# A feed-forward pipe with one step less between its stages, in a macaron transformer layer

## The chip, the cores and the metric

The kernel runs on one core of a Trainium2 chip. Its engines work side by side, each through a queue of its own in order: TensorE (PE, with its weight loads PEld) multiplies and transposes, VectorE (DVE) and ScalarE (ACT) work on elements, GpSimd (POOL) on elements and across partitions, SyncE (SP) issues transfers. They wait for one another by semaphores. The metric is the time of one execution on the device in microseconds (us), median of three runs.

## The reference

The input x is 8 x 512 x 128 in fp32. The layer is half a feed-forward, attention, and half a feed-forward with the same weights again:

```python
x = x + 0.5 * ffn(layernorm(x))
x = x + attn(layernorm(x))
x = x + 0.5 * ffn(layernorm(x))
# ffn: three blocks, weights dequantised from 4 bits, with a low-rank part
for blk in range(3):
    y = qlora_linear(h, weights 2*blk)
    y = layernorm(y) * gamma + beta
    y = gelu(y)
    h = qlora_linear(y, weights 2*blk + 1) + h
```

Attention has 16 heads of rank 64.

## The kernel before

Tokens lie in tiles of 128, four tiles to a batch, eight batches. Each feed-forward phase (`ffn(0)` before the attention, `ffn(1)` after it) cuts its work into units of two batches: four units to a block, three blocks, 12 units (`STEPS`). A unit i passes through these stages, each on a fixed engine:

- `lin1(f, i)`, TensorE: the first map, for each of the two batches a matmul that adds the bias (line 899) and four for the tiles (line 902), into the PSUM bank of the batch.
- `squares(f, i)`, ScalarE: squares with their sums, for the variance (line 441).
- `seed(f, i)`, VectorE: variance and a first guess of its inverse root, two tiny operations (lines 694, 695).
- `newton(f, i)`, GpSimd: three Newton steps, 12 tiny operations (lines 333 to 336).
- `z_scaled(f, i)`, VectorE: the bank times the inverse root, to SBUF (line 703, one operation for each batch).
- `turn_z(f, i)`, TensorE: transposes z back into the bank (line 912).
- `gelu(f, i)`, ScalarE: Gelu with gamma and beta (line 449).
- `lin2(f, i)`, TensorE: the second map (line 919).
- `step_h(f, i, c)`, VectorE: adds the result to the state hT (line 710). The first map of unit i + 4, the same two batches in the next block, reads that state.

The order in each engine's queue is written out by a loop over steps, one loop for each engine. In step i, before the change, TensorE has lin1 of unit i, lin2 of unit i - 3 and the turn of unit i - 2; VectorE has step_h of unit i - 3, the seed of unit i and z_scaled of unit i - 1; ScalarE has the Gelu of unit i - 3 and the squares of unit i; GpSimd has the Newton steps of unit i. With 12 units that makes 15 steps.

Around the loops: `pre` turns the normalised input into hT (line 872; in step 1 for the second half of the batches), and `post` turns the state back at the end (also line 872) for `step_x`, which adds half of it to x (line 719). `post` of the first half stands ahead of lin2 of the last unit. In the second phase the stores of x follow step_x.

The first phase carries other work in the same queues. GpSimd folds the attention's output weights (`fold_last`, line 342) behind the first four Newtons and runs an all-reduce over partitions behind the sixth (line 355). VectorE takes maxima of the attention weights in steps 2, 3 and 5 (`weight_maxima`; the one of step 5, line 619, releases the all-reduce) and the scales that follow from it in step 7 (`weight_scales`, from line 626 on). ScalarE splits the weights into halves in steps 7 to 11 (`weight_halves`, from line 458 on), and in step 7 that waits for the scales.

VectorE's operations in seed are chained: `link` makes the second wait for the first. The waits that matter below:

```python
dve.wait_ge(sq_ready, at(f, i, 1))             # seed(f, i)
pool.wait_ge(seed_ready, f * STEPS + i + 1)    # newton(f, i)
dve.wait_ge(rstd_ready, f * STEPS + i + 1)     # z_scaled(f, i)
pe.wait_ge(z_full, at(f, i, c))                # turn_z(f, i)
act.wait_ge(z_turned, at(f, i, c))             # gelu(f, i)
pe.wait_ge(gl_ready, at(f, i, c))              # lin2(f, i)
dve.wait_ge(lin2_done, at(f, i, c))            # step_h(f, i, c)
```

Of the kernel before, what the change touches and what calls it, by code (L numbers as in the profile page):

```python
# [22 lines left out]
def macaron(nc, x_d, q_d, k_d, vo_d, qw_d, sc_d, bias_d, la_d, lb_d, gam_d, bet_d, out_d):  # L23
# [14 lines left out]
    STEPS = NB * UNITS  # L38
# [8 lines left out]
    with ctx:  # L47
# [167 lines left out]
        def unit_batches(i):  # L215
            return [(c, 2 * (i % UNITS) + c) for c in range(2)]

        def at(f, i, c):

            return (f * STEPS + i) * 2 + c + 1  # L220
# [191 lines left out]
        def _(act):  # L412
# [8 lines left out]
            def pre(f, s):  # L421
                for c in range(SG):
                    b = s * SG + c
                    act.wait_ge(pre_t, f * B + b + 1)
                    nc.scalar.activation(hT[:, b, :], bank[b], ACT.Copy).then_inc(h0_ready, 1)

            def norm_apply(u, s, batches=range(SG // 2, SG)):

                act.wait_ge(moments_ready, u + 1)
                for c in batches:  # L430
                    for t in range(c * TT, (c + 1) * TT):
                        ins = nc.scalar.activation(xhat[:, s * GT + t, :], x[:, s * GT + t, :], ACT.Identity,
                                                   scale=rstd[:, s, t:t + 1], bias=shift[:, s, t:t + 1])
                    ins.then_inc(xhat_a, 1)

            def squares(f, i):
                for c, b in unit_batches(i):
                    act.wait_ge(lin1_done, at(f, i, c))
                    for t in range(TT):
                        cols = slice(t * D, (t + 1) * D)  # L440
                        ins = nc.scalar.activation(work_b[:, b, cols], bank[b][:, cols], ACT.Square,
                                                   accum_out=sumsq[:, i % UNITS, c * TT + t:c * TT + t + 1])
                    ins.then_inc(sq_ready, 1)

            def gelu(f, i):
                n = i // UNITS
                for c, b in unit_batches(i):
                    act.wait_ge(z_turned, at(f, i, c))
                    nc.scalar.activation(work_a[:, b, :], bank[b], ACT.Gelu, scale=gam[:, n:n + 1],
                                         bias=bet[:, n:n + 1]).then_inc(gl_ready, 1)  # L450
# [23 lines left out]
            def halves_tokens(u, b):  # L474
                wait_xhat(act, u, b % SG)
                tiles = slice(b * TT, (b + 1) * TT)
                nc.scalar.activation(xn_hi[:, tiles, 0:D - 1], xhat[:, tiles, 0:D - 1], ACT.Copy).then_inc(xnh_ready, 1)

            def halves_turned(b, src):
                act.wait_ge(xn_t, b + 1)  # L480
                nc.scalar.activation(xt_hi[:, b, :], src, ACT.Copy).then_inc(xth_ready, 1)

            def ffn(f):
                if f == 0:
                    norm_apply(0, 0)
                pre(f, 0)
                if f == 0:
                    act.wait_ge(bias_clear, 1)
                    act.wait_ge(bias_turned, 1)
                    rows = ps[0:3, SG + 3, 0:NB * D].rearrange("p (n d) -> p n d", n=NB)  # L490
                    nc.scalar.activation(bias_rows[0:3, :, :], rows, ACT.Copy).then_inc(bias_ready, 1)
                for i in range(STEPS + 3):
                    if i >= 3:
                        gelu(f, i - 3)
                    if i < STEPS:
                        squares(f, i)
                    if i == 1:
                        norm_apply(4 * f + 1, 1)
                        pre(f, 1)
                    if f == 0:  # L500
                        weight_halves(i)
                if f == 0:
                    norm_apply(2, 0)
                    for b in range(SG):
                        halves_turned(b, bank[b])
                    for b in range(SG):
                        halves_tokens(2, b)
# [87 lines left out]
        def _(dve):  # L595
# [49 lines left out]
            def norm_means(s):  # L645
                for t in range(GT):
                    ins = nc.vector.bn_aggr(mv[:, s, t, :], stats[:, t, :])
                link(dve, ins)
# [49 lines left out]
            def z_scaled(f, i):  # L698
                dve.wait_ge(rstd_ready, f * STEPS + i + 1)
                for c, b in unit_batches(i):  # L700
                    tiles = "p (t d) -> p t d"
                    scale = u_rstd[:, i % UNITS, c * TT:(c + 1) * TT].rearrange("p (t a) -> p t a", a=1)
                    nc.vector.tensor_tensor(work_b[:, b, :].rearrange(tiles, d=D), bank[b].rearrange(tiles, d=D),
                                            scale.to_broadcast([128, TT, D]), ALU.mult).then_inc(z_full, 1)

            def step_h(f, i, c):

                n, b = i // UNITS, 2 * (i % UNITS) + c
                dve.wait_ge(lin2_done, at(f, i, c))
                nc.vector.scalar_tensor_tensor(hT[:, b, :], bank[b], bias[:, 2 * n + 1:2 * n + 2], hT[:, b, :],  # L710
                                               ALU.add, ALU.add).then_inc(h_ready, 1)
# [14 lines left out]
            def ffn(f):  # L726
                if f:
                    norm_stats([B - 1])
                else:
                    norm_stats(range(SG, B), loaded=True)  # L730
                norm_means(1)
                norm_sigmas(1)
                norm_apply(1)
                for i in range(STEPS + 3):
                    if i >= 3 and i < STEPS + 2:
                        step_h(f, i - 3, 0)
                        step_h(f, i - 3, 1)
                    if i < STEPS:
                        seed(f, i)
                    if 1 <= i <= STEPS:  # L740
                        z_scaled(f, i - 1)
                    if f == 0 and i in (2, 3):
                        weight_maxima(i - 2)
                    if f == 0 and i == 5:
                        weight_maxima(2)
                    if f == 0 and i == 7:
                        weight_scales()
                step_x(f, 0)
                if f == 0:
                    dve.wait_ge(x1_ready, SG)  # L750
                    norm_stats(range(SG))
                    norm_means(0)
                    norm_sigmas(0)
                    norm_apply(0)
                step_h(f, STEPS - 1, 0)
                step_h(f, STEPS - 1, 1)
                step_x(f, 1)
                if f == 0:
                    for b in range(SG):
                        split(b, bank[b])  # L760
# [99 lines left out]
        def _(pe):  # L860
# [45 lines left out]
            def turn_z(f, i):  # L906

                for c, b in unit_batches(i):
                    pe.wait_ge(z_full, at(f, i, c))
                    for t in range(TT):  # L910
                        cols = slice(t * 128, (t + 1) * 128)
                        ins = nc.tensor.transpose(bank[b][:, cols], work_b[:, b, cols], ident[:, :])
                    ins.then_inc(z_turned, 1)

            def lin2(f, i):
                n = i // UNITS
                for c, b in unit_batches(i):
                    pe.wait_ge(gl_ready, at(f, i, c))
                    nc.tensor.matmul(bank[b], wt[:, 2 * n + 1, :], work_a[:, b, :], start=True,  # L919
                                     stop=True).then_inc(lin2_done, 1)  # L920
# [10 lines left out]
            def ffn(f):  # L931
                if f == 0:
                    pre(0, 0)
                    turn_bias()
                    pe.wait_ge(prep_v, 1)
                    pe.wait_ge(bias_ready, 1)
                for i in range(STEPS + 3):
                    if i < STEPS:
                        lin1(f, i)
                    if i == 1:  # L940
                        pre(f, 1)
                    if i >= 3:
                        if i == STEPS + 2:
                            post(f, 0)
                        lin2(f, i - 3)
                    if 2 <= i < STEPS + 2:
                        turn_z(f, i - 2)
                if f == 0:
                    for b in range(SG):
                        turn_xn(2, b, bank[b])  # L950
                post(f, 1)
# [180 lines left out]
```

## Time and profile before

| what | value |
| --- | --- |
| three runs, us | 1061.88, 1062.44, 1064.54 (median 1062.44) |
| profiled execution, us | 1065.14 |
| its span, first to last instruction, us | 1063.3 |
| mean granted clock of TensorE | 0.967 of full speed |
| TensorE busy | 992.4 us, 93% of the span |
| VectorE busy | 806.0 us, 76% |
| ScalarE busy | 802.3 us, 75% |
| GpSimd busy | 785.8 us, 74% |

Busy times and all rows come from the one profiled execution, the runs are timed without a profile. "Granted clock" is the share of its full clock of 2.4 GHz that TensorE was given; 0.50 is 1.2 GHz. In a row of the timeline stand the start, the time from the first start to the last end of the instructions merged in it, the engine, the line of the kernel, the operation, what it writes and reads, the shape and the count; in square brackets the idle time of the engine just before, and what ended it. DVE, ACT, POOL and PE are the engines' names there.

### The profile page before, as it was taken

The page shows a single profiled execution, that of the slowest core. Times are in us where ns is not written, and L with a number is a line of the kernel's source. Part 1 is how long each engine was busy: PE and PEld are TensorE (multiplying, and loading weights), DVE is VectorE, ACT ScalarE, POOL GpSimd, SP SyncE. Part 2 cuts the span into 40 slices and gives each one's busy share as a digit, 9 for nine tenths or more (in the row PEclk, how much of TensorE's full clock was granted, in tenths as well). Part 3 has the DMA queues.
Part 4 walks back from the last instruction along what each step waited for, and adds up shares of the span by engine and source line. Part 5 has one row for each costly group of instructions (what it writes and reads, how often), then busy time and mean ns, then how long its engine had stood idle before and what let it go on. Part 6 is the DMA issues. An engine that isn't in the chain of part 4 may idle for free.

```text
span 1063.3 us, 21754 instructions
## 1 busy us (share of the span) xinstructions
PE 992.4 (93%) x6145; PEld 515.5 (48%) x6145; DVE 806.0 (76%) x1335; ACT 802.3 (75%) x1294; POOL 785.8 (74%) x707
## 2 busy tenths in 40 slices
PE   4858578999999999999999999999999999997897
PEld 4736324444444444444444444444444444443775
DVE  7635887777777777777777777777777777778566
ACT  3847358788888888878888888788888888876874
POOL 3625237888888888888888888888888888887442
PEclk9978769999999999999999999999999999998899
DMA  9000021222222222222222222222222222220002
GB/s 235 2 0 1 20 70 41 64 62 62 63 63 62 59 59 59 59 59 59 59 59 59 62 62 64 63 62 62 63 63 62 59 59 59 59 60 1 1 2 80
DMA packets 71675, 59.02 MB, mean 56 GB/s; under 512 B 11168, under 2 KB 70560, under 8 KB 71648
## 3 DMA queue, kind: packets, MB, share of 16 engines
q1 hardware_dynamic: 71392, 58.31, 22.4%
q10 hardware_dynamic: 256, 0.39, 0.2%
q8 instruction: 12, 0.20, 0.1%
q14 instruction: 15, 0.12, 0.0%
HBM read 6.23 MB, written 2.10 MB: 8 GB/s over the span
## 4 chain that ended last, share of the span: by engine, by line
PE 84%; DVE 8%; ACT 3%; POOL 2%; issue 2%; DMA 1%; SPq 0%; DVEq 0%; POOLq 0%; ACTq 0%
PE ps L996 11%; PE ps L986 10%; PE ps L998 10%; PE ps L997 10%; PE ps L987 10%; PE ps L973 6%; PE ps L1009 3%; PE ps L965 3%; PE ps L1008 3%; PE ps L919 3%; PE ps L1010 3%; PE ps L967 3%; PE ps L966 3%; PE ps L902 2%; PE ps L979 1%
## 5 line engine op out<-in xcount | busy, mean ns | idle before, releaser
L375 POOL TENSOR_TENSOR p_lo<-work_b,p_hi 128x1024 f16<-128x1024 f32 x256 | 539.8, 2131 | 149.3 <-ACT p_hi L527 149.3
L780 DVE TENSOR_REDUCE mcol<-ps 128x2 f16<-128x1024 f32 x256 | 301.8, 1224 | 40.6 <-PE ps L973 40.5
L522 ACT ACTIVATE work_b<-ps,exp_scale 128x1024 f32<-128x1024 f32 x256 | 271.4, 1111 | 37.7 <-PE ps L987 37.4
L527 ACT ACTIVATE p_hi<-work_b 128x1024 f16<-128x1024 f32 x256 | 255.9, 1054 | 0.0
L986 PE MATMUL ps<-head_ops 128*128 128x512 f16 x512 | 195.3, 381 | 3.1 <-DVE mcol L780 1.7
L996 PE MATMUL ps<-p_hi,xn_hi 128*128 128x512 f16 x512 | 195.7, 382 | 0.0
L987 PE MATMUL ps<-head_ops 128*128 128x512 f16 x512 | 195.2, 381 | 0.0
L997 PE MATMUL ps<-p_hi,xn_lo 128*128 128x512 f16 x512 | 194.9, 381 | 0.0
L998 PE MATMUL ps<-p_lo,xn_hi 128*128 128x512 f16 x512 | 194.8, 380 | 0.0
L381 POOL TENSOR_TENSOR x<-x,o_sb 128x512 f32 (+1 forms) x128 | 163.1, 1274 | 10.4 <-DVE o_sb L799 10.4
L532 ACT ACTIVATE y_hi<-ps 128x512 f16<-128x512 f32 x128 | 76.5, 597 | 116.4 <-PE ps L998 116.2
L786 DVE CAST head_ops<-ps 64x1024 f16<-64x1024 f32 x64 | 78.6, 1227 | 37.2 <-PE ps L979 37.2
L1008 PE MATMUL ps<-vo_hi,y_hi 128*128 (+1 forms) x512 | 98.5, 222 | 6.9 <-DVE y_lo L790 6.9
L790 DVE TENSOR_TENSOR y_lo<-ps,y_hi 128x512 f16<-128x512 f32 x128 | 88.5, 691 | 14.6 <-ACT y_hi L532 8.8
L1009 PE MATMUL ps<-vo_lo,y_hi 128*128 (+1 forms) x512 | 94.4, 222 | 0.0
L1010 PE MATMUL ps<-vo_hi,y_lo 128*128 (+1 forms) x512 | 93.9, 221 | 0.0
L799 DVE TENSOR_TENSOR o_sb<-ps,rinv 128x512 f32<-128x512 f32 x128 | 88.4, 691 | 7.0
L986 PEld LDWEIGHTS ps<-head_ops 128*128 128x128 f16 x512 | 50.2, 98 | 73.6 <-DVE mcol L780 15.5
L973 PE MATMUL ps<-pair_ops 64*128 64x512 f16 x512 | 79.7, 387 | 5.1 <-ACT work_b L522 2.6
L795 DVE RECIPROCAL rinv<-ps 128x4 f32<-128x4 f32 x128 | 23.3, 182 | 76.7 <-PE ps L1010 74.7
L996 PEld LDWEIGHTS ps<-p_hi,xn_hi 128*128 (+1 forms) x512 | 50.2, 98 | 64.3 <-issue 27.1
L998 PEld LDWEIGHTS ps<-p_lo,xn_hi 128*128 (+1 forms) x512 | 50.3, 98 | 61.1 <-issue 1.1
(113 smaller groups left out, 1397.2 us busy)
## 6 DMA issues: line engine op xcount, KB each, us to landing
head_ops<-pair_ops SPq DMA_DIRECT2D x512, 64.0 KB, 2.0
head_ops<-pair_ops SPq DMA_DIRECT2D x128, 128.0 KB, 2.4
x<-x_dram SPq DMA_DIRECT2D x8, 256.0 KB, 6.4
out<-x SPq DMA_DIRECT2D x8, 256.0 KB, 3.0
vo_last<-wvo_dram SPq DMA_DIRECT2D x1, 1024.0 KB, 13.5
qk<-wq_dram SPq DMA_DIRECT2D x1, 512.0 KB, 5.3
qk<-wk_dram SPq DMA_DIRECT2D x1, 512.0 KB, 6.2
scl<-scales_dram ACTq DMA_DIRECT2D x8, 48.0 KB, 4.9
```

The lines of the kernel that those rows point to most:

```text
L375: pool.tensor_tensor(p_lo[:, par, rows, :], p32[:, par, rows, :], p_hi[:, par, rows, :], ALU.subtract).then_inc(plo_done, 1)
L381: pool.tensor_tensor(rows, rows, o_sb[:, par, :, :], ALU.add).then_inc(x_added, 1)
L522: nc.scalar.activation(p32[:, par, 2 * a:2 * a + 2, :], s_ps[a], ACT.Exp, scale=exp_scale[:, 0:1]).then_inc(exp_done, 1)
L527: nc.scalar.activation(p_hi[:, par, 2 * a:2 * a + 2, :], p32[:, par, 2 * a:2 * a + 2, :], ACT.Copy).then_inc(phi_done, 1)
L780: nc.vector.tensor_reduce(mcol[:, par, t, M_ROWS], s_ps[t % 2], AX.X, ALU.max, negate=True).then_inc(max_red, 1)
L973: ins = nc.tensor.matmul(s_ps[t % 2][:, e, :], pair_ops[half, buf, 0, t * 128:(t + 1) * 128], pair_ops[half, buf, 2, :], start=True, stop= ...
L986: nc.tensor.matmul(s_ps[a][:, u % 2, :], k1[:, ring, keys], q1[:, ring, :], start=True, stop=False)
L987: ins = nc.tensor.matmul(s_ps[a][:, u % 2, :], k2[:, ring, keys], q2[:, ring, :], start=False, stop=True)
L996: nc.tensor.matmul(y_ps, xh, p_hi[:, par, u, :], start=(u == 0), stop=False)
L997: nc.tensor.matmul(y_ps, xl, p_hi[:, par, u, :], start=False, stop=False)
L998: ins = nc.tensor.matmul(y_ps, xh, p_lo[:, par, u, :], start=False, stop=(u == TT - 1))
L1008: nc.tensor.matmul(o, y_hi[:, cols], vh, start=True, stop=False)
```

## The change

The loops of TensorE, ScalarE and VectorE get one step less. lin2, the Gelu and step_h of a unit come two steps behind its first map instead of three; the turn of z comes one step behind instead of two. In VectorE's step the order becomes z_scaled of unit i - 1, seed of unit i, step_h of unit i - 2; it was step_h, seed, z_scaled. GpSimd's loop, the extra work of the first phase and all operations stay as they are.

```diff
@@ ScalarE, ffn @@
-                for i in range(STEPS + 3):
-                    if i >= 3:
-                        gelu(f, i - 3)
+                for i in range(STEPS + 2):
+                    if i >= 2:
+                        gelu(f, i - 2)
                     if i < STEPS:
                         squares(f, i)
@@ VectorE, ffn @@
-                for i in range(STEPS + 3):
-                    if i >= 3 and i < STEPS + 2:
-                        step_h(f, i - 3, 0)
-                        step_h(f, i - 3, 1)
+                for i in range(STEPS + 2):
+                    if 1 <= i <= STEPS:
+                        z_scaled(f, i - 1)
                     if i < STEPS:
                         seed(f, i)
-                    if 1 <= i <= STEPS:
-                        z_scaled(f, i - 1)
+                    if i >= 2 and i < STEPS + 1:
+                        step_h(f, i - 2, 0)
+                        step_h(f, i - 2, 1)
                     if f == 0 and i in (2, 3):
                         weight_maxima(i - 2)
@@ TensorE, ffn @@
-                for i in range(STEPS + 3):
+                for i in range(STEPS + 2):
                     if i < STEPS:
                         lin1(f, i)
                     if i == 1:
                         pre(f, 1)
-                    if i >= 3:
-                        if i == STEPS + 2:
+                    if i >= 2:
+                        if i == STEPS + 1:
                             post(f, 0)
-                        lin2(f, i - 3)
-                    if 2 <= i < STEPS + 2:
-                        turn_z(f, i - 2)
+                        lin2(f, i - 2)
+                    if 1 <= i < STEPS + 1:
+                        turn_z(f, i - 1)
```

## Rows read from the trace of the kernel before

**Rows 1.** Head of the page: the whole span.

```profile
span 1063.3 us, 21754 instructions
```

**Rows 2.** Busy time by stretch: stretch, its length, engines, granted clock, DMA share, GB/s.

```profile
core 0: us, PE busy (x) PEld busy (x) DVE busy (x) ACT busy (x) POOL busy (x), PEclk, DMA share, GB/s
...
99.00:101.00 2.00, 1.96 (x3) 0.93 (x4) 0.04 (x1) 0.66 (x1) 1.67 (x6) 0.57 0.00 0
...
1006.72:1045.16 38.44, 38.44 (x241) 29.80 (x240) 23.54 (x49) 30.32 (x151) 19.32 (x96) 1.00 0.01 1
...
998.07:1000.20 2.13, 2.13 (x10) 1.98 (x9) 1.02 (x2) 0.60 (x1) 1.53 (x8) 0.50 0.00 0
...
1045.00:1050.00 5.00, 4.14 (x22) 2.48 (x20) 4.05 (x9) 2.35 (x4) 2.47 (x13) 1.00 0.00 0
```

**Rows 3.** Timeline of one step of the second phase, all engines.

```profile
1026.82 0.38 PE L899 MATMUL ps<-bias_rows,ones_b 128*128 128x512 bf16 x1
...
1030.09 1.61 DVE L710 SCALAR_TENSOR_TENSOR hT<-ps,bias,hT 128x512 f32<-128x512 f32 x2 [1.72 <-PE ps L919]
1030.15 0.22 ACT L441 ACTIVATION_READ_ACCUMULATOR work_b<-ps 128x1 f32 x1
...
1030.75 1.04 PE L912 MATMUL ps<-ident,work_b 128*128 128x128 f32 x8
...
1031.62 0.16 DVE L694 TENSOR_SCALAR u_var<-sumsq 128x8 f32<-128x8 f32 x1
...
1032.13 0.20 POOL L333 TENSOR_TENSOR u_t<-u_rstd 128x8 f32<-128x8 f32 x1 [1.48 <-DVE u_rstd L695]
```

**Rows 4.** Timeline of VectorE, z_scaled after a wait: first phase, then second.

```profile
72.17 1.29 DVE L703 TENSOR_TENSOR work_b<-ps,u_rstd 128x512 f32<-128x512 f32 x2 [10.11 <-POOL u_rstd L336]
73.38 0.19 DVE L626 TENSOR_SCALAR pow<-pow 128x3 int32<-128x3 int32 x1
...
999.17 1.29 DVE L703 TENSOR_TENSOR work_b<-ps,u_rstd 128x512 f32<-128x512 f32 x2 [3.21 <-POOL u_rstd L336]
```

**Rows 5.** Timeline of the second phase's fill: TensorE and ScalarE.

```profile
998.07 0.63 PE L899 MATMUL ps<-bias_rows,ones_b 128*128 128x512 bf16 x1
...
1002.77 1.28 ACT L449 ACT_TABLE_LOAD   x1
```

**Rows 6.** Timeline of the first phase: VectorE, GpSimd, ScalarE and TensorE.

```profile
33.77 1.29 DVE L703 TENSOR_TENSOR work_b<-ps,u_rstd 128x512 f32<-128x512 f32 x2 [3.23 <-POOL u_rstd L336]
...
53.65 2.27 DVE L619 TENSOR_REDUCE amax<-vo 128x1 f32<-128x2048 f32 x1
...
68.81 0.19 POOL L333 TENSOR_TENSOR u_t<-u_rstd 128x8 f32<-128x8 f32 x1 [6.98 <-issue]
...
74.44 1.15 ACT L458 ACTIVATE w_hi<-qk,inv 128x1024 f16<-128x1024 f32 x1 [14.04 <-DVE exp_scale L633]
...
98.05 0.94 ACT L449 ACTIVATE work_a<-ps,bet,gam 128x512 f32<-128x512 f32 x1
...
99.04 3.58 PE L919 MATMUL ps<-work_a,wt 128*128 128x512 f32 x4 [2.56 <-ACT work_a L449]
...
106.72 1.91 PE L872 MATMUL ps<-ident,hT 128*128 128x128 f32 x16
```

**Rows 7.** Timeline of the second phase's drain: VectorE and TensorE.

```profile
1049.89 1.29 DVE L703 TENSOR_TENSOR work_b<-ps,u_rstd 128x512 f32<-128x512 f32 x2 [0.49 <-POOL u_rstd L336]
...
1052.62 1.91 PE L872 MATMUL ps<-ident,hT 128*128 128x128 f32 x16
...
1055.66 1.40 DVE L710 SCALAR_TENSOR_TENSOR hT<-ps,bias,hT 128x512 f32<-128x512 f32 x2
```

**Rows 8.** Timeline of GpSimd and VectorE: a fold, and two operations that overlap.

```profile
38.34 0.73 POOL L342 TENSOR_TENSOR vo<-vo,vo_last 128x256 f32<-128x256 f32 x1
...
969.10 1.27 POOL L381 TENSOR_TENSOR x<-x,o_sb 128x512 f32 x1
...
969.21 1.19 DVE L602 TENSOR_SCALAR rstd<-var 128x16 int32<-128x16 int32 x1
```

## The prediction

> **What bounds the kernel now.** The change touches only the two feed-forward phases (about 21 to 125 us, and 985 us to the end), so I read stretches, not shares of the whole span of 1063.3 us [rows 1]. First the busy time by stretch: from 1006.72 to 1045.16 us of the second phase TensorE is busy 38.44 of 38.44 us at its upper clock level of 2.4 GHz (granted 1.00), while VectorE, ScalarE and GpSimd are busy 24, 30 and 19 us [rows 2]. These are eight steps, so a step lasts 4.805 us and TensorE alone sets it.
>
> Then one step in order of time [rows 3]. TensorE: the first map (lin1) starts at 1026.82, the turn of z at 1030.75, so lin1 and lin2 take 3.93 us together and the turn the other 0.87 us of the step. ScalarE ends the squares at 1030.37, 3.55 us after lin1 starts. On VectorE step_h runs at 1030.09, and only behind it the seed at 1031.62, though its squares were ready 1.25 us earlier; the Newton steps on GpSimd start at 1032.13, 0.51 us after the seed. z_scaled of the unit before follows the seed at once, for its Newton steps were long done. The reader is to see slack: no queue but TensorE's is ever late.
>
> Two other stretches count. At the fill of the second phase TensorE does lin1 of unit 2 at 998.07, while VectorE waits 3.21 us for GpSimd and starts z of unit 0 only at 999.17 [rows 4, 5]. In the first phase, the largest hole is the all-reduce on GpSimd: its maximum is started on VectorE at 53.65, Newton of unit 6 comes at 68.81, and ScalarE gets the scale for its weight halves at 74.44 [rows 6].
>
> **The change, step by step.** Nothing is added or removed in work: same instructions, and no DMA moves. What changes is three orders. Call z(i) the start of z_scaled of unit i.
>
> *The ring.* VectorE now runs z(i-1), seed(i), step_h(i-2). The seed was ahead of z of the unit before; now it is queued behind it, and z waits for Newton. So z(i-1), seed(i), Newton(i) and z(i) form a ring, once per step. Its price in rows: from z to the next instruction on VectorE 1.21 us (72.17 to 73.38) [rows 4]; seed to Newton 0.51 us [rows 3]; Newton's first operation to z 3.36 us, the hop included (68.81 to 72.17) [rows 4, 6]. Sum 5.08 us. TensorE needs 4.805, so the ring becomes the bound, by 0.275 us a step. step_h, 1.61 us, is what it buys: it runs inside Newton's 3.36 us (z + 1.5 to z + 3.1) and costs nothing while lin2 is there by then. It is: in a ring of 5.08 us the turn of z(i-1) ends 1.8 us after z(i-1), and lin1 and lin2 end 3.9 us later, just after z(i) begins. The other loop, lin1 over squares, seed, Newton, z and turn to lin1 two steps on, costs 3.55 + 0.51 + 3.36 + 1.8 = 9.2 us for two steps, 4.6 each, so it doesn't bind.
>
> *Second phase, fill.* TensorE's order puts the turn of unit 0 ahead of lin1 of unit 2. The turn can't start before z(0) has written a unit, about 0.73 us after 999.17 (half of the 1.29 us of the two units, and a hop [rows 4]), at 999.90; before, lin1(2) ran in that time. After the turn (0.87 us, or twice that at the half clock) lin1(2) starts at 1000.8 to 1001.65 and not at 998.07. At the upper clock its squares end 3.55 us later, at 1004.35, before the ring wants them (z(1) + 1.21 = 999.17 + 5.08 + 1.21 = 1005.46): free. At the half clock one lin1 unit takes 2.13 us (granted 0.50, 998.07 to 1000.20 [rows 2]), two take 4.26, the squares end at 1007.2: 1.7 us late. I take 0.7, a little under the middle, since the stretch at 0.50 that the trace shows lies before 1000.20 [rows 2]. The table load in front of the first Gelu, 1.28 us at 1002.77 [rows 5], lies before the squares of unit 2; if it starts only when the turn is done, they end at 1005.6, 0.2 us late, inside these bounds.
>
> So z(11) = 999.17 + 11 x 5.08 + 0.7 = 1055.75, where it was 1049.89 [rows 7].
>
> *Second phase, drain.* This is where the saved step shows. After z(11) only its turn (to z + 1.8, the second unit's z being last) stands before the final turns (post); lin2(10) is already done, which before lay between. step_h of the last unit follows 3.04 us after post starts (1052.62 to 1055.66), the end 7.64 us after that [rows 1, 7]. Sum 12.5 us; before it was 13.4. The end comes at 1068.25: +5.0 us, bounds +4.3 (no late squares) to +6.0.
>
> *First phase, to the all-reduce.* z(0) = 33.77 [rows 6] stays. z(4) = 33.77 + 4 x 5.08 = 54.1, plus 0.7 for the clock at the same fill. GpSimd also folds weights for 1.4 us behind each of the first four Newtons (one of its two operations: 0.73 us [rows 8]); the next Newton is wanted 1.72 us later, so the fold is covered, but the seed now falls on its last 0.15 us. A small VectorE operation on SBUF alone, of the form of the seed's second one (the first takes 0.16 us [rows 3]), lasted 1.19 us: it ended at 970.40, with GpSimd's addition that ran from 969.10 for 1.27 us [rows 8]. So I add 0.15 us to four seeds, 0.5 us together: z(4) = 55.3. The Trainium skill's GPSIMD Engine Reference (Specifications) says that GpSimd shares its SBUF interfaces with VectorE and contends with VectorE instructions that use both ports or two SBUF inputs; the row agrees, and without that rule or row the sum would be 0.5 us less.
>
> The maximum over vo comes behind z(4) (1.21), two seed operations (0.3) and step_h (1.5): 58.3, where it was 53.65, +4.6. Everything up to Newton(6) hangs on it (15.16 us, 53.65 to 68.81 [rows 6]); the all-reduce keeps its length. z(6) moves by the same 4.6, and the weight scales, which followed z directly (72.17 to 74.44), now stand behind seed(7) and step_h(5), 1.8 us more: ScalarE resumes at 80.8, +6.4.
>
> *First phase, after it.* ScalarE then has the same list as before, weight halves, four pairs of Gelus and four of squares, 23.6 us (74.44 to 98.05 [rows 6]). But the last Gelu pair in it is unit 9's, not unit 8's. Before, two round trips (Gelu, lin2, turn) stood between 98.05 and post at 106.72, 8.67 us; now one does. At full clock a trip is 3.6 us, with lin2 at the half clock (3.58 us after an idle of 2.56, granted 0.57 [rows 2, 6]) 5.3. So 3.4 to 5.1 us come back, and up to 1 us more from shorter waits for TensorE inside the list. 6.4 - 3.4 - 1.0 is 2, less in full clock: I take +1.5, bounds -1.6 (5.2 late, both gifts whole, waits 1.7 shorter) to +4.0 (7.4 late, 3.4 back).
>
> **The sum.** +5.0 + 1.5 = +6.5 us. The profiled execution took 1065.14 us with a span of 1063.3; its own time would become 1071.6. It lay 2.7 us above the median of the runs, 1062.44, so I give the median plus 6.5: 1068.9. The bounds are +2.7 to +10.
>
> **The rivals.**
> *Ring, but the first phase gives nearly all of it back.* The same 5.08 us per step, yet TensorE stays at its upper clock after the all-reduce and ScalarE's list shrinks: -1.6 + 4.3 = +2.7, 1065.1. For: the spread of the bounds above; against: TensorE stands idle over 2 us before the last lin2, as it did when lin2 took 3.58 us [rows 6].
>
> *TensorE stays the bound, and the saved step shows: faster.* If the ring closed in under 4.805 us, TensorE would run its steps without a gap from lin1(2) on. The place is VectorE's queue between z and seed, the price 0.275 us a step, the point of decision a ring of 4.8. Then post(0) of the second phase would come at 1000.8 + 10 steps of 4.805 + 2.6 (lin2, turn) = 1051.5, 1.2 us earlier than 1052.62, and the first phase would end some 2 us earlier: -3.2, 1059.2. For it speaks only that TensorE is the bound now; against it, that all three terms of the ring stand in rows, and nothing lets a seed pass a z ahead of it in the same queue.
>
> *TensorE loses its clock in the steps.* It now pauses about 0.28 us each step. If that sent it to 1.2 GHz, a step would need up to 9.6 us. A single spell of some 5 us costs about 2.5, two spells in each phase +10: 1079. Against: from 1045 to 1050 us TensorE pauses between its turns, 4.14 of 5.00 us busy, and the granted clock is 1.00 [rows 2]. [...]
>
> **How the numbers follow.** The forecast has 0.76, the first rival 0.10, faster 0.05, the clock 0.05; 0.04 remains for a ring that is hidden but whose fill costs (+1, no change to be measured). What a measurement here tells from no change is 0.3%, 3.2 us: 1059.3 to 1065.6. Of the forecast's own bounds the lowest tip lies below 1065.6, some 0.03. So faster 0.05, same 0.10 + 0.04 + 0.03 = 0.17, slower 0.78. The range goes from 1064.5, a little below the first rival, to 1072.4, the upper bounds of both phases; it leaves out the faster case and the clock's.
>
> **What would show it.** In the profile after, z_scaled should start every 5.08 us in the second phase, each time ended by GpSimd's last Newton operation; GpSimd should wait about 1.7 us per step for the seed; step_h should start without a wait or a short one; TensorE should pause 0.2 to 0.3 us before each turn, waiting for VectorE, at granted clock 1.00. lin1(2) should start near 1001 us of the old scale, Newton(6) 4 to 5 us later than 68.81, and post of the first phase within 4 us of 106.72. Steps of 4.8 us would refute the ring; a granted clock of 0.5 inside the steps would make the loss larger; a Newton(6) that isn't late would take the first phase's term away.

## The result and the profile after

The changed kernel takes 1068.64 us (median of 4 runs, 1066.90 to 1068.83) where the one before takes 1062.91 on the same chip (4 runs, 1061.88 to 1064.54): a ratio of 1.0049, 95% interval 1.0031 to 1.0066, so 5.2 us slower (3.3 to 7.0). The forecast was 1068.9.

One step of the second phase, all engines, from the timeline of the changed kernel; it answers to [rows 3].

```profile
1022.24 1.29 DVE L703 TENSOR_TENSOR work_b<-ps,u_rstd 128x512 f32<-128x512 f32 x2 [2.46 <-POOL u_rstd L336]
...
1022.99 1.26 PE L912 MATMUL ps<-ident,work_b 128*128 128x128 f32 x8 [0.15 <-DVE work_b L703]
1023.45 0.16 DVE L694 TENSOR_SCALAR u_var<-sumsq 128x8 f32<-128x8 f32 x1
...
1023.72 1.40 DVE L710 SCALAR_TENSOR_TENSOR hT<-ps,bias,hT 128x512 f32<-128x512 f32 x2
1023.96 0.20 POOL L333 TENSOR_TENSOR u_t<-u_rstd 128x8 f32<-128x8 f32 x1 [1.75 <-DVE u_rstd L695]
...
1024.08 0.38 PE L899 MATMUL ps<-bias_rows,ones_b 128*128 128x512 bf16 x1
...
1026.30 1.88 PE L919 MATMUL ps<-work_a,wt 128*128 128x512 f32 x4
...
1027.06 0.20 POOL L336 TENSOR_TENSOR u_rstd<-u_rstd,u_t 128x8 f32<-128x8 f32 x1
...
1027.29 1.29 DVE L703 TENSOR_TENSOR work_b<-ps,u_rstd 128x512 f32<-128x512 f32 x2 [2.17 <-POOL u_rstd L336]
```

Follow the brackets round: z (1022.24) lets the seed run on VectorE 1.21 us later (1023.45), the seed starts Newton on GpSimd 0.51 us later (1023.96, after a wait of 1.75 us), and Newton's last operation ends z's wait 3.33 us after it began (1027.29). The ring takes 5.05 us. step_h runs without a wait inside it. Nobody else is late.

Now the busy time of five such steps, and the waits from 1022 to 1048 us (waiting engine and tile, what ended the wait: us in total, times, longest).

```profile
core 0: us, PE busy (x) PEld busy (x) DVE busy (x) ACT busy (x) POOL busy (x), PEclk, DMA share, GB/s
1022.99:1048.24 25.25, 25.25 (x150) 18.13 (x151) 14.24 (x31) 18.46 (x90) 11.99 (x60) 1.00 0.00 1
...
998.30:1000.44 2.14, 2.14 (x11) 1.98 (x10) 0.00 (x0) 0.95 (x2) 1.51 (x8) 0.50 0.00 0
```

```profile
DVE work_b L703 <- POOL u_rstd L336: 13.3, 6, 2.5
POOL u_t L333 <- DVE u_rstd L695: 8.7, 5, 1.8
ACT work_a L449 <- PE ps L912: 5.8, 5, 1.4
PEld ps L912 <- DVE work_b L703: 4.6, 10, 1.0
```

This is the trap of this case. TensorE is "busy" 25.25 of 25.25 us, as in [rows 2], and yet it is not the bound: its turn of eight small matmuls has stretched from 1.04 us [rows 3] to 1.26. The pause of some 0.2 us lies inside the turn, between its two batches, and is counted as busy; only the weight loads (PEld), which wait for z ten times in five steps, betray it. Once, at 1022.99, there is a wait of 0.15 us ahead of the turn as well. The granted clock is 1.00, so the steps cost no clock. The second line shows the fill's half clock, spoken of below.

The fill and the drain of the second phase, VectorE and TensorE; they answer to [rows 4, 5, 7].

```profile
995.80 1.29 DVE L703 TENSOR_TENSOR work_b<-ps,u_rstd 128x512 f32<-128x512 f32 x2 [3.48 <-POOL u_rstd L336]
...
1000.84 1.29 DVE L703 TENSOR_TENSOR work_b<-ps,u_rstd 128x512 f32<-128x512 f32 x2 [3.48 <-POOL u_rstd L336]
1002.95 0.17 DVE L694 TENSOR_SCALAR u_var<-sumsq 128x8 f32<-128x8 f32 x1 [0.82 <-ACT work_b L441]
...
1016.90 1.29 DVE L703 TENSOR_TENSOR work_b<-ps,u_rstd 128x512 f32<-128x512 f32 x2 [2.16 <-POOL u_rstd L336]
...
1052.55 1.29 DVE L703 TENSOR_TENSOR work_b<-ps,u_rstd 128x512 f32<-128x512 f32 x2 [2.17 <-POOL u_rstd L336]
...
996.54 1.97 PE L912 MATMUL ps<-ident,work_b 128*128 128x128 f32 x8 [1.63 <-DVE work_b L703]
998.30 0.63 PE L899 MATMUL ps<-bias_rows,ones_b 128*128 128x512 bf16 x1
...
1054.38 1.91 PE L872 MATMUL ps<-ident,hT 128*128 128x128 f32 x16
```

From z(0) to z(11) it is 1052.55 - 995.80 = 56.75 us, 50.72 before [rows 4, 7]; from z(11) to the end of the span of 1065.1 us it is 12.55, 13.41 before. In the fill TensorE waits 1.63 us for z(0), turns at the half clock (1.97 us for the turn instead of 1.04), and starts lin1(2) 2.50 us after z(0); the squares come 0.82 us after VectorE is free for the seed.

The first phase, VectorE, GpSimd, ScalarE and TensorE, for [rows 6].

```profile
32.28 1.29 DVE L703 TENSOR_TENSOR work_b<-ps,u_rstd 128x512 f32<-128x512 f32 x2 [3.49 <-POOL u_rstd L336]
33.49 0.16 DVE L694 TENSOR_SCALAR u_var<-sumsq 128x8 f32<-128x8 f32 x1
...
55.27 2.27 DVE L619 TENSOR_REDUCE amax<-vo 128x1 f32<-128x2048 f32 x1
...
32.21 1.41 POOL L342 TENSOR_TENSOR vo<-vo,vo_last 128x256 f32<-128x256 f32 x2
...
70.66 0.19 POOL L333 TENSOR_TENSOR u_t<-u_rstd 128x8 f32<-128x8 f32 x1 [7.05 <-issue]
...
77.83 1.15 ACT L458 ACTIVATE w_hi<-qk,inv 128x1024 f16<-128x1024 f32 x1 [14.79 <-DVE exp_scale L633]
...
99.27 1.73 ACT L449 ACTIVATE work_a<-ps,bet,gam 128x512 f32<-128x512 f32 x2
...
100.38 1.98 PE L919 MATMUL ps<-work_a,wt 128*128 128x512 f32 x4 [2.03 <-ACT work_a L449]
...
103.30 1.91 PE L872 MATMUL ps<-ident,hT 128*128 128x128 f32 x16
```

Counted from z(0): the maximum that releases the all-reduce starts 22.99 us later (before 19.88), Newton(6) 38.38 (35.04), ScalarE's halves 45.55 (40.67), the last Gelu pair 66.99 (64.28), post 71.02 (72.95). The all-reduce is about 3 us late, 2.7 us are left of that at the last Gelu, and the tail behind it gives 4.6 us back.

**Two stretches for every run.** Of each kernel one profiled execution has these lengths, read from the timeline: first phase, from TensorE's first turn of the second half's input (`pre`) to post; second phase, from the same turn to the end of the span; and the usual distance between two z in the second phase.

| kernel | first phase us | second phase us | z to z us |
|---|---|---|---|
| before | 77.7 | 68.9 | 4.80 |
| before_again (before, once more) | 74.7 | 69.0 | 4.81 |
| the change | 75.8 | 74.0 | 5.05 |
| ph1_only (change in first phase only) | 76.6 | 68.0 | 4.80 |
| ph1_again (the same) | 78.4 | 69.0 | 4.81 |
| ph2_only (change in second phase only) | 78.2 | 74.0 | 5.05 |
| seed_first | 79.7 | 79.6 | 5.70 |
| newton2_before | 71.7 | 68.9 | 4.80 |
| newton2_after | 73.3 | 68.3 | 4.81 |
| newton4_before | 84.3 | 69.1 | 4.50, then 4.80 |
| newton4_after | 89.7 | 87.8 | 6.17 |
| seed_pool | 76.0 | 69.0 | 4.81 |
| fill_order | 76.1 | 73.1 | 5.05 |
| dve_newton | 62.4 | 68.9 | 4.81 |

The second phase repeats to within 1 us (68.0 to 69.1 where TensorE is the bound). The first doesn't: 74.7 to 78.2 with the old order, 75.8 to 78.4 with the new. A single profile can't tell what the change does there. The stretch between the two phases, which lies outside the loops that the edits change, runs from 885.2 to 888.4 us in the same profiles; so the total of one execution can't tell it either.

### The profile page after: what moved, and what is told of

Read it like the earlier page. It is cut to its first block, busy times and chain, and to the rows that moved or that the text cites. A ratio compares the mean times of both kernels' runs of the same rounds, so it can differ in the third digit from the quotient of the medians.

```text
span 1065.1 us, 21754 instructions
## 1 busy us (share of the span) xinstructions
PE 994.1 (93%) x6145; PEld 513.1 (48%) x6145; DVE 803.6 (75%) x1335; ACT 802.2 (75%) x1294; POOL 785.1 (74%) x707
## 4 chain that ended last, share of the span: by engine, by line
PE 77%; DVE 11%; POOL 5%; issue 3%; ACT 2%; DMA 0%; SPq 0%; POOLq 0%; DVEq 0%; ACTq 0%
PE ps L996 11%; PE ps L986 10%; PE ps L997 10%; PE ps L998 10%; PE ps L987 10%; PE ps L973 6%; PE ps L1009 3%; PE ps L965 3%; PE ps L1008 3%; PE ps L1010 3%; DVE work_b L703 3%; PE ps L966 3%; PE ps L967 3%; PE ps L979 1%; POOL u_u L334 1%
## 5 line engine op out<-in xcount | busy, mean ns | idle before, releaser
L973 PE MATMUL ps<-pair_ops 64*128 64x512 f16 x512 | 79.7, 387 | 5.1 <-ACT work_b L522 2.6
L795 DVE RECIPROCAL rinv<-ps 128x4 f32<-128x4 f32 x128 | 23.3, 182 | 76.7 <-PE ps L1010 74.7
```

Source lines behind the costliest of these rows:

```text
L973: ins = nc.tensor.matmul(s_ps[t % 2][:, e, :], pair_ops[half, buf, 0, t * 128:(t + 1) * 128], pair_ops[half, buf, 2, :], start=True, stop= ...
```

## The experiments

**The change in one phase at a time.** The theory: the ring in the second phase makes nearly all the loss. The rival: both phases lose alike.

```diff
-                for i in range(STEPS + 2):
+                lag = 2 if f == 0 else 3     # ph1_only; f == 1 in ph2_only
+                for i in range(STEPS + lag):
...
-                    if i >= 2:
-                        gelu(f, i - 2)
+                    if i >= lag:
+                        gelu(f, i - lag)
```

and so in VectorE's and TensorE's loops, each with the order that belongs to its lag.

> The change in the first feed-forward phase alone; the second keeps the old pipe. By the ring theory (VectorE queues the seed behind z of the unit before, so z, seed and Newton form a ring of 5.05 us against TensorE's 4.805), the cost lies in the second phase: the profiled execution of the change had the first phase 1.9 us shorter from z of unit 0 to the final turns, so this kernel should take -2 to +1.5 us against the one before, 1061 to 1064.5, and z should start every 5.05 us in steps 1 to 4 of the first phase and every 4.805 us in the second. By the rival that the shorter pipe costs a fixed amount at each fill (turn of unit 0 ahead of the first map of unit 2), each phase carries half of the 5.7 us: +2.9, 1065.8.

> The change in the second phase alone. Ring theory: +5.2 us, as in the profile of the change from z of unit 0 to the end (64.1 to 69.3 us), so 1068.1; steps of 5.05 us there. Rival (a fixed price at each fill): +2.9, 1065.8.

ph1_only: 1063.94 us against 1063.47, ratio 1.0005 (0.9994 to 1.0016). ph2_only: 1067.53, ratio 1.0037 (1.0023 to 1.0052), so +3.9 us (2.4 to 5.5): this time alone would allow both theories, +5.2 and +2.9. But the first phase's half, +2.9, lies above all that the time of ph1_only allows (+1.7), and the profile of ph2_only agrees: its second phase is 74.0 us, as long as with the whole change and 5 us longer than before, while that of ph1_only is 68.0. The even split falls: nearly all of the loss is the second phase's.

**The first phase timed again, and the kernel before profiled again.** The profile of ph1_only had a first phase of 76.6, that of before one of 77.7. Is that a gain, or chance?

> The change in the first phase alone, once more. The first time the timed runs gave +0.5 us (-0.6 to +1.7) while the profile had the first phase 1 to 2 us shorter. If the gain is in the timed runs too, the median lies 1 to 2 us below the kernel before; if the profile's phase was a chance of TensorE's clock at the fill, z of unit 0 to the final turns should take longer here than 71.9 us, and the median equal the kernel before.

> The kernel before, profiled once more, for its first phase from the input turns of the second half to the final turns: 77.7 us in its first profile and 78.2 with the change in the second phase alone. If that stretch is stable it is 77.5 to 78.5 again.

ph1_again: 1063.79 against 1062.96, ratio 1.0007 (0.9995 to 1.0018), with a stretch of 78.4: chance. before_again had 74.7 and not the 77.5 to 78.5 that I expected, so the stretch of the kernel before isn't stable either. One source can be seen in the same lin2 behind the same idle, TensorE, in two executions with the same order in the first phase:

```profile
96.45 1.98 PE L919 MATMUL ps<-work_a,wt 128*128 128x512 f32 x4 [2.54 <-ACT work_a L449]
```

```profile
98.42 3.54 PE L926 MATMUL ps<-work_a,wt 128*128 128x512 f32 x4 [2.54 <-ACT work_a L449]
```

The first is before_again, the second ph2_only: after 2.54 us of idle TensorE ran lin2 in 1.98 us, at a granted clock of 1.00, or in 3.54, at 0.54. The first phase has several such idles; what decides between the two isn't shown here.

**The ring, from the side of the order.** If what matters is that the seed is queued behind z, putting it back ahead of z, with the rest of the change kept, should open this ring. My working said that it would close another: z(i-1) then waits behind seed(i), which waits for the squares of lin1(i), which TensorE has behind the turn of z(i-2).

```diff
                 for i in range(STEPS + 2):
-                    if 1 <= i <= STEPS:
-                        z_scaled(f, i - 1)
                     if i < STEPS:
                         seed(f, i)
+                    if 1 <= i <= STEPS:
+                        z_scaled(f, i - 1)
```

> The changed kernel with the seed put back ahead of z_scaled on VectorE, the pipe as short as in the change. Ring theory: the ring is cut, but the seed waits for the squares of its unit and z of the unit before stands behind it, so a step is lin1 to squares 3.55, seed 0.3, z and turn 1.8, with hops 5.7 us. That is 0.6 more a step than 5.05: some +6 us in the second phase, +3 to +5 in the first against the change, 1077 to 1080. Rival (the depth of the pipe makes the loss, VectorE's order does not matter): as the change, 1068.6 within 1 us.

1074.49 us, ratio 1.0104 (1.0085 to 1.0123): slower than the change, with a step of 5.70 us. VectorE's timeline names the other ring:

```profile
1022.14 0.17 DVE L694 TENSOR_SCALAR u_var<-sumsq 128x8 f32<-128x8 f32 x1 [2.82 <-ACT work_b L441]
...
1022.42 1.28 DVE L703 TENSOR_TENSOR work_b<-ps,u_rstd 128x512 f32<-128x512 f32 x2
...
1027.84 0.17 DVE L694 TENSOR_SCALAR u_var<-sumsq 128x8 f32<-128x8 f32 x1 [2.82 <-ACT work_b L441]
```

z now follows the seed at once, and the seed waits 2.82 us for ScalarE's squares. So VectorE's new order is not the fault by itself: with this lag the seed behind z is the better of the two. Its second phase is 5.6 us longer than the change's (79.6, 74.0), where I had worked out some 6. The total stayed 2.5 us under what I expected, and why is not shown: in the profile the first phase is 3.9 us longer than the change's (79.7, 75.8), as expected, and the stretch between the phases 2.3 us shorter, which is within its scatter.

**The ring, from the side of Newton's length.** Newton's share of the ring grows or shrinks with its number of steps, four operations each; newton2 leaves the third step out, so its output is less exact; only the times are read. Under the ring a fourth step lengthens every step of the pipe, and with two steps the ring is shorter than TensorE's 4.805 us and gone. In the kernel before, neither should change the second phase.

```diff
-                for step in range(3):
+                for step in range(2):        # newton2; range(4) in newton4
...
-                    if step < 2:
+                    if step < 1:             # newton2; step < 3 in newton4
```

> The changed kernel with two Newton steps on GpSimd instead of three in both phases; the third refinement of the inverse root is left out. Ring theory: Newton loses 4 of 12 operations, 1.14 us, the ring falls to 3.9 us, TensorE's 4.8 us is the bound again. Second phase: z every 4.8 us, 2.5 us less over its steps, 1.1 at the fill and some 1 of late squares, together -4 to -5.5; first phase -3 (1.1 at the fill, 1.0 over four steps, 1.1 behind the all-reduce). Sum -7 to -9 against the change: 1060 to 1061.5. Rival (the fill, or the clock, makes the loss): only the Newton steps that stand alone on the path get shorter, three times 1.1: 1065.2, with steps still over 5 us.

> The kernel before with two Newton steps instead of three; the third refinement of the inverse root is left out. It is the control for the same cut in the changed kernel, which took 1059.0 us. Ring theory: the old pipe hides Newton, so the second phase stays at 4.805 us a step and gains 0 to 1 us at its fill, the first gains some 2 around the all-reduce: 1060.5 to 1062. The shorter pipe without a ring is then worth some 1.5 to 3 us, where with the ring it lost 5. Rival (a shorter Newton is worth the same in both kernels): -9.6 us as in the changed kernel, 1054.

> The changed kernel with four Newton steps, a fourth refinement that the result doesn't need. Ring theory: every step of the ring gets 1.13 us longer, 6.18 us: in the second phase 11 steps and the fill, +13.6; in the first the fill, four steps, the all-reduce's Newton and the steps behind it, +8 to +11. Sum +21 to +25 against the change, 1090 to 1093.5. Rival (the fill makes the loss): only the Newtons that stand alone, three times 1.13, 1072.

> The kernel before with four Newton steps, the control for the changed kernel with four (1093.3 us). Ring theory: in the old order Newton of a unit has a whole step and the next seed to hide in; 4.5 us still fit into 4.805, so the second phase stays at 4.8 us a step and loses 0 to 1 us at the fill; the first loses 1.1 in each of four steps where GpSimd's fold stands behind Newton (4.5 + 1.4, 5.9 us a step) and 2 at the all-reduce. Sum +5 to +8, 1067.5 to 1070.5. Rival (a longer Newton costs the same in both kernels): +25, 1087.

newton2_after: 1059.03, ratio 0.9961 (0.9946 to 0.9975). newton2_before: 1058.13, ratio 0.9959 (0.9943 to 0.9976). newton4_after: 1093.26, ratio 1.0287 (1.0267 to 1.0308). newton4_before: 1071.01, ratio 1.0074 (1.0059 to 1.0089). VectorE in the second phase, newton2_after and then newton4_after:

```profile
1011.46 1.29 DVE L703 TENSOR_TENSOR work_b<-ps,u_rstd 128x512 f32<-128x512 f32 x2 [1.04 <-POOL u_rstd L336]
1013.54 0.17 DVE L694 TENSOR_SCALAR u_var<-sumsq 128x8 f32<-128x8 f32 x1 [0.79 <-ACT work_b L441]
...
1016.27 1.29 DVE L703 TENSOR_TENSOR work_b<-ps,u_rstd 128x512 f32<-128x512 f32 x2 [1.04 <-POOL u_rstd L336]
```

```profile
1035.46 1.29 DVE L703 TENSOR_TENSOR work_b<-ps,u_rstd 128x512 f32<-128x512 f32 x2 [3.29 <-POOL u_rstd L336]
...
1041.64 1.29 DVE L703 TENSOR_TENSOR work_b<-ps,u_rstd 128x512 f32<-128x512 f32 x2 [3.30 <-POOL u_rstd L336]
```

With two steps the seed waits for squares again (0.79 us) and z comes every 4.81 us: TensorE's pace. With four, every 6.18 us, 1.13 more than with three, which is one Newton step (four operations, 1.12 us in the timeline of the change: 1018.91 to 1020.03). The kernel before takes the same fourth step without a loss in the second phase (69.1 us; z comes every 4.50 us at first, then every 4.80). That is the ring shown from both sides.

Two misses. I expected newton2_before to gain next to nothing, and it gained as much as newton2_after, and not in its second phase (68.9 us) but in its first (71.7). The rows show two places: z(0) comes 3.63 us after the first turn of `pre` instead of 4.77, and z(6), which waits across the all-reduce, 12.57 us after z(5) instead of 14.54 (14.42 in before_again). In newton2_after both are shorter than in the change too (3.62 for 4.74, 14.97 for 16.34), so Newton's length counts there in both kernels. And it leaves nothing that can be measured for the saved step: with the ring out of the way the pipe of one step less is worth 0.9961 against 0.9959. I had expected 1.5 to 3 us.

**The seeds on GpSimd.** This takes the hop and VectorE's queue out of the ring, with the same arithmetic. The ring is then Newton with two more operations on GpSimd alone, and no z in it.

```diff
-                pool.wait_ge(seed_ready, f * STEPS + i + 1)
+                pool.wait_ge(sq_ready, at(f, i, 1))
+                q = i % UNITS
+                plink(pool, pool.tensor_scalar(u_var[:, q, :], sumsq[:, q, :], 1.0 / D, LN_EPS, ALU.mult, ALU.add))
+                plink(pool, pool.tensor_scalar(u_rstd[:, q, :].bitcast(I32), u_var[:, q, :].bitcast(I32), -0.5, MAGIC,
+                                               ALU.mult, ALU.add))
@@ VectorE, seed @@
-                dve.wait_ge(sq_ready, at(f, i, 1))
...
+                pass
```

> The changed kernel with both seed operations moved from VectorE to GpSimd, ahead of the Newton steps. The arithmetic is the same. Ring theory: VectorE's z no longer stands ahead of a seed, GpSimd's 14 operations of 0.285 us make 4.0 us a step, and TensorE's 4.805 is the bound again in the second phase: 11 x 0.25, 2.7 us less there; in the first phase GpSimd's fold comes on top in four steps (4.0 + 1.4, 5.4 us against 5.05), +1.4, and the steps behind the all-reduce hang on ScalarE. Sum -1 to -2.5 against the change, 1066 to 1067.5, with z every 4.8 us from unit 3 on in the second phase: so a shorter pipe without the ring still gives nothing, because TensorE idles more at the fill. Rival (the ring's whole price comes back as a gain): under 1063.

1062.24 us, ratio 0.9996 (0.9985 to 1.0007): all of the loss is gone, 4 us more than I expected. TensorE and VectorE at the second phase's fill (lines are one higher here):

```profile
991.99 3.85 PE L873 MATMUL ps<-ident,work_a 128*128 128x128 f32 x16 [3.79 <-DVE work_a L663]
995.63 1.91 PE L913 MATMUL ps<-ident,work_b 128*128 128x128 f32 x8
...
992.88 1.28 DVE L704 TENSOR_TENSOR work_b<-ps,u_rstd 128x512 f32<-128x512 f32 x2
```

z(0) comes 0.89 us after the input turns start, where it came 4.73 after them (991.07 to 995.80) in the change: its seed no longer queues behind VectorE's layernorm of the second half. The turn of unit 0 no longer has to be waited for, so the loss at the fill goes with the ring. And still it's only level with before.

**The fill.** lin1(2) ahead of turn(0), in the one step where the turn stands in its way:

```diff
+                    if i == 2:
+                        turn_z(f, 0)
                     if i >= 2:
...
                         lin2(f, i - 2)
-                    if 1 <= i < STEPS + 1:
+                    if 2 <= i < STEPS + 1:
                         turn_z(f, i - 1)
```

> The changed kernel with TensorE's first map of unit 2 put back ahead of the turn of unit 0, in step 2 alone. Ring theory: the first map of unit 2 starts when the input turns end, its squares are ready when the ring wants them, so z of unit 2 follows z of unit 1 by 5.05 us in the second phase and not by 5.97; everything behind stays at 5.05 us a step, -0.9 us from z of unit 0 to the end (69.3 to 68.4). Rival (the turn's place at the fill makes the loss): -4 us or more there.

One run: 1064.05 us. It can't be set against the change's 1068.64 as it stands, for in its profile the stretch between the phases is 2.6 us shorter, and the edit doesn't touch that. From z(0) to the end it is 1062.2 - 993.87 = 68.33 us, 69.3 in the change, and the squares are in time. VectorE:

```profile
998.91 1.29 DVE L703 TENSOR_TENSOR work_b<-ps,u_rstd 128x512 f32<-128x512 f32 x2 [3.48 <-POOL u_rstd L336]
...
1003.96 1.29 DVE L703 TENSOR_TENSOR work_b<-ps,u_rstd 128x512 f32<-128x512 f32 x2 [2.16 <-POOL u_rstd L336]
```

5.05 us from z(1) to z(2) instead of 5.97: the fill's order costs 0.9 us.

The rest is more than 0.245 us (5.05 less 4.805) in each step. In the kernel before, the first z and the last came sooner than TensorE's pace; VectorE there, between 999.17 [rows 4] and 1049.89 [rows 7]:

```profile
1003.07 1.28 DVE L703 TENSOR_TENSOR work_b<-ps,u_rstd 128x512 f32<-128x512 f32 x2
...
1046.31 1.28 DVE L703 TENSOR_TENSOR work_b<-ps,u_rstd 128x512 f32<-128x512 f32 x2
```

From z(0) to z(1) it was 3.90 us and from z(10) to z(11) 3.58; the ring makes both 5.05, which costs 1.14 and 1.48 us. The nine steps between cost 2.20 together, the late squares 0.92, one long step of 5.34 us another 0.29, and the drain gives 0.86 back: 5.17 us from z(0) to the end (64.13 before, 69.30 now).

**A version that beats both.** The largest hole in TensorE's row of the kernel before is this wait in the first phase (timeline, TensorE):

```profile
76.31 3.78 PE L919 MATMUL ps<-work_a,wt 128*128 128x512 f32 x4 [12.28 <-ACT work_a L449]
```

The Gelu that it waits for stands behind the halves at 74.44, these behind the scales, these behind z(6) at 72.17, and this behind Newton(6), which GpSimd starts only at 68.81, behind the all-reduce and a pause of 6.98 us that no wait in the profile explains [rows 4, 6]. So, in the kernel before, VectorE takes Newton of units 6 to 8 (`newton_v`, nine small operations; its code is left out here), and the weight scales and halves come two steps later:

```diff
-                newton(0, i)
+                if i not in (6, 7, 8):
+                    newton(0, i)
...
-                        weight_halves(i)
+                        weight_halves(i - 2)
...
+                    if f == 0 and i in (6, 7, 8):
+                        newton_v(f, i)
...
-                    if f == 0 and i == 7:
+                    if f == 0 and i == 9:
```

> The kernel before with one thing changed in the first phase alone: the Newton steps of units 6 to 8 run on VectorE, as nine small operations, while GpSimd is held by the all-reduce; the weight scales and the weight halves come two steps later. It touches the hole of 12.3 us in which TensorE waits behind the all-reduce, which the change of the pipe left as long as it was. If that hole hangs on Newton of unit 6 alone, TensorE runs on at 4.8 us a step and most of the hole goes: -7 to -11 us, 1052 to 1056. If ScalarE's wait for the weight scales makes the hole by itself, it only moves two steps on: -2 to +2.

1049.01 us, ratio 0.9870 (0.9854 to 0.9886), 13.9 us faster than before and more than I expected; what the surplus is stays open. The first phase takes 62.4 us. VectorE, TensorE and ScalarE in it (lines are shifted by up to 15):

```profile
62.27 0.15 DVE L704 SCALAR_TENSOR_TENSOR rs_t<-u_rstd 128x8 f32<-128x8 f32 x1
...
63.87 0.17 DVE L706 SCALAR_TENSOR_TENSOR u_rstd<-rs_u,u_rstd 128x8 f32<-128x8 f32 x1
...
65.43 0.38 PE L914 MATMUL ps<-bias_rows,ones_b 128*128 128x512 bf16 x1
...
70.24 0.38 PE L914 MATMUL ps<-bias_rows,ones_b 128*128 128x512 bf16 x1
...
74.61 1.98 PE L934 MATMUL ps<-work_a,wt 128*128 128x512 f32 x4 [1.99 <-ACT work_a L450]
...
72.74 1.15 ACT L459 ACTIVATE w_hi<-qk,inv 128x1024 f16<-128x1024 f32 x1 [3.75 <-DVE exp_scale L634]
```

Newton costs VectorE 1.77 us a unit there, lin1 comes every 4.81 us (65.43 to 70.24) straight through the all-reduce, and ScalarE waits 3.75 us for the scales instead of 14.04 [rows 6]. TensorE's wait of 12.28 us is gone; none from 54 to 90 us is longer than 2.07, and the one at 74.61 is 1.99. What the later scales and halves give by themselves, without the moved Newtons, was not run.

## Why the prediction was right

The mechanism held, and so did the size, the last digits of it by luck: 6.5 us were added to a median of 1062.44, while the change cost 5.2 us (3.3 to 7.0) on a median of 1062.91, and the first phase's share was some 1 us too large. Step by step, by the names of the prediction:

- *The ring*: forecast 5.08 us, measured 5.05, ended by Newton each time, GpSimd waiting 1.75 us (forecast about 1.7), step_h without a wait. Its place is shown by newton2 and newton4. Newton to z is 3.33 us where 3.36 were put in. Only the form of TensorE's pause differed: not a wait ahead of the turn, but a longer turn.
- *Second phase, fill*: the order of turn(0) and lin1(2) mattered as worked out. lin1(2) starts 2.50 us after z(0), 1001.67 on the old scale (forecast 1000.8 to 1001.65). The late squares cost 0.92 us (z(1) to z(2) 5.97 less 5.05), forecast 0.7 within 0 to 1.7; fill_order takes this cost away.
- z(11): 56.75 us after z(0), forecast 56.58. That is close because errors offset one another: eleven rings are 0.33 us shorter than forecast, the squares 0.22 later, and one step is longer. This step, 1016.90 to 1022.24, took 5.34 us; from the seed to Newton it was 0.80 us there instead of 0.51. ph2_only and fill_order have a step like it (5.33, 5.34) at the same place; what it is stays open.
- *Second phase, drain*: 12.55 us, forecast 12.5. Together the second phase lost 5.1 us by the profile (68.9 to 74.0), forecast +5.0.
- *First phase, to the all-reduce*: the direction held, the sizes were too large. Counted from z(0), the maximum came 3.1 us later (forecast 4.6), Newton(6) 3.3 (4 to 5), ScalarE 4.9 (6.4). Two terms were wrong. The fold made no seed later: the one at 33.49, under the fold that ran from 32.21 for 1.41 us, took its usual 0.16 us, so the 0.5 us for it is nothing. It shared only the fold's last 0.13 us, less than it takes by itself, and ended 0.03 us behind it, as the operation of [rows 8] ended 0.03 us behind GpSimd's. So the contention that the Trainium skill's GPSIMD Engine Reference (Specifications) tells of is neither shown nor excluded by that row. And the 0.7 for the clock at the fill was nothing in this execution: from z(0) to z(4) it is 32.28 to 52.47, four rings of 5.05. In ph1_again, with the same order there, the squares were late and it cost 0.8 us (z(1) to z(2) 5.86 us).
- *First phase, after it*: the list took 21.4 us (forecast 23.6 less up to 1, so 1.2 us more were gained), the tail 4.03 where it was 8.67, so 4.6 came back (forecast 3.4 to 5.1).
- The first phase as a whole is the term that was mis-sized: +1.5 in the sum (-1.6 to +4.0), timed by itself +0.5 and +0.7 us (the two ratios), with intervals that reach from -0.6 to +1.9. Part of it was TensorE's clock after idle, which I gave a fixed price, and which came out differently after the same idle (1.98 and 3.54 us, above).

The parts timed alone give some 0.6 + 3.9 = 4.5 us, the whole 5.2 (3.3 to 7.0): no more than the intervals allow.

Of the rivals, *TensorE stays the bound and the saved step shows* is false in its first half, as the ring says, and its price was wrong as well: newton2_after is this case made true, and it gains nothing over newton2_before. *TensorE loses its clock in the steps* is refuted by a granted clock of 1.00 in the steps. *The first phase gives nearly all of it back* isn't what the times of ph1_only and ph1_again show.

## What to carry to other kernels

Before a stage is moved in an in-order queue, write down the loop that the new order closes through the other engines, add up its rows, and compare it with the busy time of the bounding engine per step: here 5.05 us against 4.805, closed by one seed that was put behind one z. A pipe with a step less gains nothing where the bounding engine is full already; what it saves in fill and drain was too little to be measured here. And look first at the largest hole in the bounding engine's row: three Newton units moved to an engine that was waiting there, with the scales two steps later, gave 13.9 us, where the reordering could give or take five.

## What the runs showed of the hardware

- A matmul group that waits between its batches is still shown as busy: 25.25 of 25.25 us with some 0.2 us of pause in each of five turns. The duration of the group (1.26 instead of 1.04 us) shows it.
- After 2.54 us of idle, the same lin2 of TensorE ran in 1.98 us in one execution (granted clock 1.00) and in 3.54 in another (0.54). The first phase, which has several such idles, was 74.7 to 78.2 us long in profiles with the same order.
- A small VectorE operation that starts under a GpSimd operation can last until that one ends. In the kernel before, the one of [rows 8] took 1.19 us, and the next two (lines 605 and 606, at 970.44 and 972.52) 2.04 us each, under GpSimd's line 375; the same two take 0.17 and 0.18 us from 974.80 on. Each ended 0.03 us behind GpSimd's. Whether a seed that falls on more than the last 0.13 us of a fold would be held is not shown.
